# A one-layer gated cross-attention and expert kernel: second group by its own transfers, maxima kept in PSUM, zero matmuls in each shift

## What was changed

Transfers: xs and ys, which hold groups 1 to 3, are each cut into group 1 (128 KB) and groups 2 and 3 (256 KB). The statistics of all rows move ahead of the first group's queries on VectorE and of the first scores on TensorE; GpSimd makes 1/sigma and -mean/sigma. ScalarE normalises group 1 (one multiply and add with these), where GpSimd did it before; GpSimd keeps groups 2 and 3. The maxima are written to the first four columns of the scores' own bank instead of to SBUF, so the next scores into that bank wait for their last reader (m_lo) and not for the reduction. Filler matmuls at the start: 21 before the statistics and 10 after the second scores, where there were 22, 5 and 5. Each of the eight shifts has two matmuls of a zero tile accumulated into its bank.

```diff
-FILL_START, FILL_MAX, FILL_STAT = 22, 5, 5
+FILL_INPUT, FILL_FIRST, FILL_SHIFT = 21, 10, 2
@@ maxima
+        def maxima_of(p):
+            return S[p % 2][:, 0, 0:2 * TC]
@@ sync
-            sp.dma_start(xs[:, :, :], xs_dram).then_inc(xs_in, 16)
+            sp.dma_start(xs[:, 0, :], xs_dram[:, 0, :]).then_inc(x1_in, 16)
+            sp.dma_start(ys[:, 1:, :], ys_dram[:, 1:, :]).then_inc(ys_in, 16)
+            sp.dma_start(xs[:, 1:, :], xs_dram[:, 1:, :]).then_inc(xs_in, 16)
@@ gpsimd
-            pool.tensor_tensor(wmv[:, 1:2], wve[:, :], mhalf[:, :], ALU.pow).then_inc(w_rstd, 1)
+            pool.tensor_tensor(wrm[:, 0:1], wve[:, :], mhalf[:, :], ALU.pow).then_inc(w_rstd, 1)
+            pool.wait_ge(w_rstd, 1)
+            pool.tensor_scalar(wrm[:, 1:2], wrm[:, 0:1], wmv[:, 0:1], -1.0, ALU.mult, ALU.mult).then_inc(w_shift, 1)
...
+            def normalised_queries(g):
+                pool.wait_ge(rows_done, 1)
+                pool.tensor_scalar(q[:, g, :], xs[:, g - 1, :], rows_rm[:, g, 0:1], rows_rm[:, g, 1:2],
+                                   ALU.mult, ALU.add).then_inc(q_done, 1)
...
-            pool.wait_ge(ys_in, 16)
+            pool.wait_ge(y1_in, 16)
+            pool.wait_ge(kn_done, 2)
+            pool.wait_ge(qs_ready[0], 1)
             stacked_keys(1)
             stacked_queries(1)
...
             for g in range(2, GROUPS):
                 stacked_keys(g)
+                normalised_queries(g)
                 stacked_queries(g)
@@ scalar
-            act.dma_start(ys[:, :, :], ys_dram).then_inc(ys_in, 16)
+            act.dma_start(ys[:, 0, :], ys_dram[:, 0, :]).then_inc(y1_in, 16)
...
+            act.wait_ge(y1_in, 16)
+            act.activation(kn[:, 1, :], ys[:, 0, :], ACT.Copy, scale=sgk).then_inc(kn_done, 1)
             act.wait_ge(q0_done, 1)
             act.activation(qn[:, 0, :], q[:, 0, :], ACT.Copy, scale=sgq).then_inc(qn0_done, 1)
-            act.wait_ge(ys_in, 16)
-            act.activation(kn[:, 1:GROUPS, :], ys[:, :, :], ACT.Copy, scale=sgk).then_inc(kn_done, 1)
+            act.wait_ge(rows_mm, 1)
+            act.activation(rows_rm[:, :, :].rearrange("p g n -> p (g n)"), row_statistics, ACT.Copy).then_inc(rows_done, 1)
+            act.wait_ge(x1_in, 16)
+            act.wait_ge(rows_done, 1)
+            act.activation(q[:, 1, :], xs[:, 0, :], ACT.Identity, scale=rows_rm[:, 1, 0:1],
+                           bias=rows_rm[:, 1, 1:2]).then_inc(q_done, 1)
...
+            act.wait_ge(ys_in, 16)
+            act.activation(kn[:, 2:GROUPS, :], ys[:, 1:, :], ACT.Copy, scale=sgk).then_inc(kn_done, 1)
@@ vector: q0, ks0, qs0 now behind bn_stats, bn_aggr and wve of the rows
-                dve.tensor_reduce(nmx[:, p, :], S[p % 2][:, :, :].rearrange("p h (c s) -> p (h c) s", s=L),
+                dve.tensor_reduce(maxima_of(p), S[p % 2][:, :, :].rearrange("p h (c s) -> p (h c) s", s=L),
@@ tensor
-                    pe.wait_ge(s_max, p - 1)
+                    pe.wait_ge(m_lo, p - 1)
...
                 pe.matmul(shifted, identr[:, :], qs[:, p // 2, :], start=True, stop=False)
+                for _ in range(FILL_SHIFT):
+                    pe.matmul(shifted, idle[:, 0:128], idle[:, :], start=False, stop=False)
                 pe.wait_ge(m_lo, p + 1)
...
-            busy(FILL_START)
+            busy(FILL_INPUT)
+            spread_statistics()
             scores(0)
             scores(1)
-            busy(FILL_MAX)
-            spread_statistics()
-            busy(FILL_STAT)
+            busy(FILL_FIRST)
             pe.wait_ge(identr_set, 1)
             shift(0)
             scores(2)
```

More of the change, by code:

```diff
@@ L104, in flamingo_kernel @@
         wve = sb("wve", [W, 1])
+        wrm = sb("wrm", [W, 2])
         wmr = sb("wmr", [W, GROUPS, 2])
-        rows_mr = sb("rows_mr", [128, GROUPS, 2])
+        rows_rm = sb("rows_rm", [128, GROUPS, 2])
         q = sb("q", [128, GROUPS, L])
@@ L112, in flamingo_kernel @@
         ks = sb("ks", [128, GROUPS, L], F32R)
-        nmx = sb("nmx", [128, PAIRS, 2 * TC])
         vtok = sb("vtok", [128, TC, W])
@@ L162, in flamingo_kernel @@
         MR = ps("MR", [128, 2, L])
-        x0_in, y0_in, xs_in, ys_in, x_in, const_in, v_in, gates_in, xT_in = (
-            sem(n) for n in ("x0_in", "y0_in", "xs_in", "ys_in", "x_in", "const_in", "v_in", "gates_in", "xT_in"))
+        x0_in, y0_in, x1_in, y1_in, xs_in, ys_in, x_in, const_in, v_in, gates_in, xT_in = (
+            sem(n) for n in ("x0_in", "y0_in", "x1_in", "y1_in", "xs_in", "ys_in", "x_in", "const_in", "v_in", "gates_in", "xT_in"))
         w_in = [sem(f"w_in{j}") for j in range(NB)]
@@ L171, in flamingo_kernel @@
                              "gates_done", "identr_set"))
-        x0_bn, x0_mv, x0_ve, x0_rstd, q0_done, qn0_done, w_bn, w_mv, w_ve, w_rstd, w_spread, rows_mm, rows_done = (
+        x0_bn, x0_mv, x0_ve, x0_rstd, q0_done, qn0_done, w_bn, w_mv, w_ve, w_rstd, w_shift, w_spread, rows_mm, rows_done = (
             sem(n) for n in ("x0_bn", "x0_mv", "x0_ve", "x0_rstd", "q0_done", "qn0_done", "w_bn", "w_mv", "w_ve",
-                             "w_rstd", "w_spread", "rows_mm", "rows_done"))
+                             "w_rstd", "w_shift", "w_spread", "rows_mm", "rows_done"))
         kn_done, q_done, qn_done = sem("kn_done"), sem("q_done"), sem("qn_done")
@@ L268, in _ @@
             pool.wait_ge(w_ve, 1)
-            pool.tensor_tensor(wmv[:, 1:2], wve[:, :], mhalf[:, :], ALU.pow).then_inc(w_rstd, 1)
+            pool.tensor_tensor(wrm[:, 0:1], wve[:, :], mhalf[:, :], ALU.pow).then_inc(w_rstd, 1)
+            pool.wait_ge(w_rstd, 1)
+            pool.tensor_scalar(wrm[:, 1:2], wrm[:, 0:1], wmv[:, 0:1], -1.0, ALU.mult, ALU.mult).then_inc(w_shift, 1)
             pool.wait_ge(const_in, 16)
-            pool.wait_ge(w_rstd, 1)
-            pool.tensor_tensor(wmr[:, :, :], wmv[:, :].unsqueeze(1).to_broadcast([W, GROUPS, 2]),
+            pool.wait_ge(w_shift, 1)
+            pool.tensor_tensor(wmr[:, :, :], wrm[:, :].unsqueeze(1).to_broadcast([W, GROUPS, 2]),
                                cst[:, C_OWN:C_OWN + GROUPS].unsqueeze(2).to_broadcast([W, GROUPS, 2]),
@@ L276, in stacked_keys @@
             def stacked_keys(g):
-                pool.wait_ge(kn_done, 2)
                 pool.tensor_tensor(ks[:, g, :], ys[:, g - 1, :], kn[:, g, :].bitcast(F32), ALU.add).then_inc(ks_ready[g], 1)
+            def normalised_queries(g):
+                pool.wait_ge(rows_done, 1)
+                pool.tensor_scalar(q[:, g, :], xs[:, g - 1, :], rows_rm[:, g, 0:1], rows_rm[:, g, 1:2],
+                                   ALU.mult, ALU.add).then_inc(q_done, 1)
             def stacked_queries(g):
[L281 to L284, removed]
                 pool.wait_ge(q_done, g)
@@ L296, in _ @@
                                tg[:, 0:1], 1.0, ALU.mult, ALU.mult).then_inc(vt_set, 1)
+            pool.wait_ge(ys_in, 16)
+            pool.wait_ge(kn_done, 3)
+            pool.wait_ge(xs_in, 16)
             for g in range(2, GROUPS):
                 stacked_keys(g)
+                normalised_queries(g)
                 stacked_queries(g)
@@ L314, in _ @@
             act.activation(kn[:, 0, :], y0[:, 0:L], ACT.Copy, scale=sgk).then_inc(kn_done, 1)
+            act.wait_ge(y1_in, 16)
+            act.activation(kn[:, 1, :], ys[:, 0, :], ACT.Copy, scale=sgk).then_inc(kn_done, 1)
             act.wait_ge(q0_done, 1)
             act.activation(qn[:, 0, :], q[:, 0, :], ACT.Copy, scale=sgq).then_inc(qn0_done, 1)
-            act.wait_ge(ys_in, 16)
-            act.activation(kn[:, 1:GROUPS, :], ys[:, :, :], ACT.Copy, scale=sgk).then_inc(kn_done, 1)
+            act.wait_ge(rows_mm, 1)
[4 more added lines that the diff above has]
+                           bias=rows_rm[:, 1, 1:2]).then_inc(q_done, 1)
             act.wait_ge(const_in, 16)
             act.activation(identr[:, :], ident, ACT.Copy).then_inc(identr_set, 1)
-            act.wait_ge(rows_mm, 1)
-            act.activation(rows_mr[:, :, :].rearrange("p g n -> p (g n)"), row_statistics, ACT.Copy).then_inc(rows_done, 1)
+            act.wait_ge(ys_in, 16)
+            act.activation(kn[:, 2:GROUPS, :], ys[:, 1:, :], ACT.Copy, scale=sgk).then_inc(kn_done, 1)
             act.wait_ge(gates_in, 16)
@@ L396, in _ @@
             dve.tensor_scalar(x0ve[:, :], x0mv[:, 1:2], EPS, float(CH), ALU.add, ALU.mult).then_inc(x0_ve, 1)
[L397 to L401, removed]
             dve.wait_ge(x_in, 16)
             dve.bn_stats(wst[:, :], xtok[:, :]).then_inc(w_bn, 1)
-            dve.wait_ge(qn0_done, 1)
-            dve.tensor_tensor(qs[:, 0, :], q[:, 0, :], qn[:, 0, :].bitcast(F32), ALU.add).then_inc(qs_ready[0], 1)
             dve.wait_ge(w_bn, 1)
@@ L409, in _ @@
             dve.tensor_scalar(wve[:, :], wmv[:, 1:2], EPS, float(CH), ALU.add, ALU.mult).then_inc(w_ve, 1)
+            dve.wait_ge(x0_rstd, 1)
+            dve.tensor_scalar(q[:, 0, :], x0[:, 0:L], x0mv[:, 0:1], x0rs[:, 0:1],
```

(10 more changed lines are left out.)

## The program it belongs to

```python
# x, ctx: (8, 128, 256); per core one batch element
def attn(qkv, y):                      # 16 heads of 8 channels, over 256 positions
    q = qkv.reshape(bs*16, 8, 256); k = v = y.reshape(bs*16, 8, 256)
    w = softmax(einsum('bct,bcs->bts', q*scale, k*scale))
    return einsum('bts,bcs->bct', w, v).reshape(bs, -1, 256)
x = x + tanh(g_xattn) * attn(layernorm(x), ctx_2048)
x = x + tanh(g_ffn) * ffn(layernorm(x))   # shared expert of 352, 8 experts of 176, top 2 by limited groups
```

## Where the time went without the edit

| what | us |
|---|---|
| time, median of 3 runs (range) | 65.62 (65.52 to 65.91) |
| profiled execution, its own time | 65.89 |
| profiled execution, span of its slowest core (core 1) | 64.1 |
| spans of the 8 cores | 59.8 to 64.1 |
| TensorE busy, core 1 | 55.1 (86%) |
| VectorE, ScalarE, GpSimd busy, core 1 | 31.3, 21.7, 13.5 |

### One profiled run, no edit

One profiled execution on the slowest core, in us unless ns is written; L12 is line 12 of the kernel. 1 busy time (PEld: TensorE's weight loads), 2 busy tenths in 40 slices (PEclk: granted clock), 3 DMA queues, 4 the chain that ended last, 5 costly groups with the idle time before them and its releaser, 6 DMA issues.

```text
span 64.1 us, 832 instructions; the slowest of 8 cores (59.8 to 64.1 us)
## 1 busy us (share of the span) xinstructions
PE 55.1 (86%) x290; PEld 37.1 (58%) x290; DVE 31.3 (49%) x88; ACT 21.7 (34%) x40; POOL 13.5 (21%) x26
## 2 busy tenths in 40 slices
PE   2998592297779999999899699999999999999930
PEld 2997571294654473653453196655445788888800
DVE  4146799089799457220020555348577851500030
ACT  0932443075266666447330200031213223502300
POOL 6003358998985000000000000300000000000000
PEclk9999999975555555555555555557999999999999
DMA  0498899999999987000000000000000000000002
GB/s 0 141 189 218 260 318 295 334 298 352 322 325 366 350 341 286 27 0 0 0 0 0 0 0 5 0 0 0 0 0 10 0 0 0 0 0 0 0 0 82
DMA packets 2307, 7.24 MB, mean 113 GB/s; under 512 B 384, under 2 KB 1280, under 8 KB 2176
## 3 DMA queue, kind: packets, MB, share of 16 engines
q1 hardware_dynamic: 2016, 6.67, 32.2%
q10 hardware_dynamic: 288, 0.52, 3.6%
HBM read 7.07 MB, written 0.13 MB: 112 GB/s over the span
## 4 chain that ended last, share of the span: by engine, by line
PE 67%; DMA 12%; POOL 8%; issue 3%; ACT 2%; SPq 2%; DVE 1%; POOLq 0%
PE S L710 18%; DMA xs<-xs_dram 12%; PE MR L735 9%; PE ST L567 8%; PE AV L630 8%; PE ST L710 4%; PE MR L610 4%; POOL q L283 4%; PE S L678 4%; PE MR L630 3%; PE MR L613 3%; PE ST L725 2%; ACT probs L336 2%; POOL qn L286 2%; POOL qs L288 1%
## 5 line engine op out<-in xcount | busy, mean ns | idle before, releaser
L710 PE MATMUL S<-wgu,cT 128*128 128x256 f32 (+3 forms) x32 | 12.0, 534 | 0.0
L417 DVE TENSOR_REDUCE nmx<-S 128x4 f32<-128x1024 f32 x8 | 9.8, 1221 | 4.4 <-PE S L562 4.4
L710 PEld LDWEIGHTS S<-wgu,cT 128*128 128x128 f32 x32 | 7.1, 230 | 3.9 <-issue 3.6
L336 ACT ACTIVATE probs<-ST 128x1024 f32<-128x1024 f32 x7 | 7.2, 1025 | 6.0 <-PE ST L567 6.0
L558 PE MATMUL ST<-idle 128*128 128x256 f32 x32 | 6.8, 384 | 1.2 <-DVE idle L386 1.2
L562 PE MATMUL S<-ks,qs 32*128 32x256 f32 x32 | 4.2, 410 | 3.3 <-issue 2.5
L567 PE MATMUL ST<-qm,ks 32*128 32x256 f32 x32 | 6.0, 464 | 1.3 <-POOL qs L288 0.7
L558 PEld LDWEIGHTS ST<-idle 128*128 128x128 f32 x32 | 6.1, 285 | 1.3 <-DVE idle L386 1.2
L735 PE MATMUL MR<-wd,hT 128*128 128x256 f32 (+1 forms) x28 | 6.7, 379 | 0.0
L630 PE MATMUL AV<-probs,vt 128*32 128x256 f32 x48 | 6.5, 634 | 0.0
L567 PEld LDWEIGHTS ST<-qm,ks 32*128 32x128 f32 x32 | 3.9, 291 | 2.9 <-issue 1.5
(11 more groups left out here) (101 smaller groups left out, 65.7 us busy)
## 6 DMA issues: line engine op xcount, KB each, us to landing
wd<-wd_dram SPq DMA_DIRECT2D x1, 1792.0 KB, 18.7
wgu<-wgu_dram SPq DMA_DIRECT2D x2, 512.0 KB, 14.1
wgu<-wgu_dram SPq DMA_DIRECT2D x1, 960.0 KB, 10.9
wgu<-wgu_dram SPq DMA_DIRECT2D x1, 832.0 KB, 12.8
wgu<-wgu_dram SPq DMA_DIRECT2D x1, 712.0 KB, 8.1
ys<-ys_dram ACTq DMA_DIRECT2D x1, 384.0 KB, 6.3
xs<-xs_dram SPq DMA_DIRECT2D x1, 384.0 KB, 7.6
cst<-consts_dram SPq DMA_DIRECT2D x1, 170.0 KB, 6.4
```

What stands on the lines that cost most here:

```text
L336: act.activation(probs[:, 2 * p:2 * p + 2, :, :].rearrange("p h c t -> p (h c t)"), whole(ST2), ACT.Exp).then_inc(exp_done, 1)
L417: dve.tensor_reduce(nmx[:, p, :], S[p % 2][:, :, :].rearrange("p h (c s) -> p (h c) s", s=L), AX.X, ALU.max, negate=True).then_inc(s_max, 1)
L710: mm = pe.matmul((up_bank if up else gate_bank)(j)[:, 0:width], cT[:, c, :], w[:, c, :], start=(c == 0), stop=(c == TC - 1))
```

## Measured

The edit saved 12.0% of the run time.

The changed kernel takes 57.83 us (median, 57.70 to 60.09) where the kernel before takes 65.77 in the same comparison: a ratio of 0.880, with a 95% interval of 0.875 to 0.885. In a second series it takes 58.13 beside 65.89, ratio 0.879 (0.871 to 0.888). The profiled execution is the longest of its series, 60.09 us, because one core of it, core 4, stood at half clock until nearly 25 us.

A forecast was written before the change was run, and what follows sets the result against it. It took group 1's late data, then TensorE at half clock, to bound the kernel: 65.6 - 2.5 - 4.8 - 1.5 = 56.8 us with full clock held throughout, raised to 60.2 for the slowest core; range 56.8 to 65.4.

The forecast's parts named there:

- Scores of group 1 2.5 us earlier: At the start: group 1, out of the large transfer and off GpSimd, has its scores at about 10.0, 2.5 us earlier.
- With the gap gone the clock stays: In the attention: without the idle gap, the clock stays at 1.00 for a good part on most cores, not 0.50.
- What the zero matmuls do: In the attention's shifts: more columns in each turn, with the gap gone, help keep TensorE's clock at 1.00.
- Their cost, 0.44 us a shift at half clock, hidden at full: Zero matmuls in the shifts: 0.22 us each, 0.44 a shift, 2.6 over six at half clock; hidden at full.
- 0.8 us less a turn at full clock, 4.8 in all: Attention turns at full clock: TensorE 1.5 us with filler, VectorE's maxima bound at about 1.8; 4.8 us saved over six.
- 1.5 us behind the attention: Work after the attention: about 1.5 us more saved, by estimate, if full clock is held.
- Some taken back for the slowest of eight: Whole kernel: the slowest of eight cores decides, so the forecast was raised from 56.8 to 60.2 us.

## Afterwards

### Why the prediction held, and where its steps failed

It said 60.2 us (56.8 to 65.4) and the time is 57.83. The direction and the main cause, TensorE's clock, were right. That the time came so near is in part luck: on the core that was slowest before, the start brought 2.1 us less than its 2.5, the part behind the attention 3.1 more than its 1.5, and the two offset each other.

The main cause: TensorE runs the attention, the transposes and the first gate matmuls at 2.4 GHz instead of 1.2. On the core that was slowest before, this is 9.4 of the 9.7 us that its span lost (64.1 to 54.4). Three parts of the change are needed together. With all but the zero matmuls in the shifts the kernel took 62.17 us: in its profiled execution five of eight cores held full clock, with spans of 52.4 to 53.5 us, and three stayed at half, 58.5 to 59.9. The kernel before with these zero matmuls alone took 68.46. With the start and the zero matmuls but the maxima in SBUF, as before, it took 65.94 and 65.45 us in two series, since in 12 of 17 executions at least one core needed 61 us or more; in the profiled one of these it was a core that stayed at half clock.

- **"Scores of group 1 2.5 us earlier"**: failed on most cores. On the core read there they start at 12.42 against 12.49, though their queries are ready at 10.66 instead of 12.39. The prediction moved the data and left out what stands ahead on TensorE: the statistics now come before the first scores, TensorE waits 1.77 us for them (first scores at 8.29, before at 7.06), and ten zero matmuls run until 11.5, 2.50 us at half clock. What the start brings directly on this core is 0.4 us, at the wait for the second stacked group. On the one core where the ten ran at full clock, in 1.45 us, the scores start at 10.14, near the predicted 10.0.
- **"With the gap gone the clock stays"**: half right. The kernel before with ten zero matmuls in the gap of 2.5 us and nothing else took 65.95 us. Seven of eight cores came to the second shift at full clock, and all were at half by the fifth. On the core read, 1.22 us of the gap were left, and a second idle stretch, 1.08 us before group 2's queries. The prediction saw one idle stretch where more stand, and which of them costs the clock stays open. It also took the 1.00 of the clock column ahead of the gap for granted, where matmuls of equal size show half clock for much of that time.
- **What the zero matmuls do**: the prediction had them keep the clock at 1.00. Once the start is changed they are not needed for that: without them five of eight cores held it to the end of the attention. What they add there is to bring back, by the fourth to seventh shift, cores that came in at half. With the old start they do hold it: in the profiled executions the kernel before with ten zero matmuls in the gap kept no core at full clock, and with two more in each shift it kept six of eight. It still took 67.12 us, since in five of six executions a core or two stayed at half.
- **Their cost, 0.44 us a shift at half clock, hidden at full**: right. A turn takes 3.00 against 2.57 us at half, and 1.73 with filler against 1.67 without at full.
- **0.8 us less a turn at full clock, 4.8 in all**: the size is right, 0.84 and 4.8, for a wrong reason, which is luck. It took TensorE to need 1.5 us with filler and VectorE 1.8 to set the pace. TensorE needs 1.73 and sets it: it is busy 5.20 of 5.20 us in these turns, VectorE 4.14. Without the filler a turn still takes 1.67, and the chain that ended last then runs in part through ScalarE's exponentials, 1.03 us each.
- **1.5 us behind the attention**: too small. It is 4.6 on the core that was slowest before, 2.3 in transposes and means and 2.3 in the first gate and up matmuls, since before, its clock had come back only at 44 us.
- **Some taken back for the slowest of eight**: too much. Held throughout, the sum was 56.8, and 3.4 us were taken back. In 80 core spans of the changed kernel none was 61 us or more, and the slowest of each execution is 55.5 to 58.1 us. As two of the terms in the sum were off by more than 2 us, how much was due can't be read from it.
- **The maxima's place**, passed over in the prediction but for the longer wait, counts: with them in SBUF, and the next scores waiting for the reduction alone, those 12 of 17 executions took 64.9 to 66.5 us, and the other five 56.6 to 59.5. Whether it is the place or the wait, and how it acts on the clock, was not separated.

### What to carry to other kernels

A filler for the clock is judged on the slowest of all cores and over many executions: the same filler, put alone into the shifts of the kernel before, made 27 of 48 core spans short and the kernel slower, because at least one core of each execution stayed long at half clock and paid 0.43 us a turn. What worked here was to shorten the idle stretches and to add the filler for the cores that still come in low. Without filler in the shifts the rest of the change brought 4.4 us of about 8; that filler alone brought nothing. Read the clock from the duration of one instruction that recurs, here the first matmul of a shift with 0.39 or 0.58 us, and count it core by core.

### What the runs showed of the hardware that was not expected

- The granted clock in the records can be wrong for a whole core. In the changed kernel without zero matmuls in the shifts core 4 is listed with clock 1.000 and 59.9 us, and the first matmul of its shifts takes 0.58 us from the second to the last.
- A core that fell to half clock may stay there at full load. At 3.00 us a turn with TensorE never idle, core 4 of the changed kernel came back by 25.85 us, while core 7 of the kernel before with both fillers stayed at half to the end of the attention. In the three variants with filler in the shifts whose profiled execution had a core that stayed at half through the attention, that core had run the first two shifts at full clock (their first matmul 0.28 and 0.38 or 0.39 us) and was at half, or falling, at the third (0.52 to 0.58). Most cores that came back had been at half in the first shift. What decides between them stays open.
- GpSimd's multiply by a column and add a column on 128x256 takes 549 ns, where subtract and multiply on the same shape took 1216:

```profile
L289 POOL TENSOR_SCALAR q<-xs,rows_rm 128x256 f32<-128x256 f32 x2 | 1.1, 549 | 0.0
```

  This, 1.3 us over groups 2 and 3, is part of how those groups come sooner; it was not tried alone.
